# A shorter ring of gathered rows in the attention stage and in the last stage of a graph network kernel

### Which function is being tuned?

```python
# attention stage ("graph attention")
h = (x @ W).reshape(N, H, C)
e = a_src[src] + a_dst[dst]
e = jnp.where(e > 0, e, NEG_SLOPE * e)
m = jax.ops.segment_max(e, dst, num_segments=N)
ex = jnp.exp(e - m[dst])
denom = jax.ops.segment_sum(ex, dst, num_segments=N)
alpha = ex / (denom[dst] + 1e-16)
msg = h[src] * alpha[:, :, None]
out = jax.ops.segment_sum(msg, dst, num_segments=N)
...
# last stage: the same on the router's edges, then
w = jax.nn.softmax(topk_s, axis=-1)
for ei in range(NUM_EXPERTS):
    g = jnp.where(topk_i == ei, w, 0.0).sum(-1)
    hh = jax.nn.gelu(x @ W1[ei] + b1[ei], approximate=False)
    out = out + g[..., None] * (hh @ W2[ei] + b2[ei])
```

### What does the change do?

The ring holds five groups where it held eight in the attention stage, and six where it held ten in the last stage. Nothing else is changed; the semaphores of the ring and the condition on which POOL goes on follow from the constant.

```diff
 class Stage2:
-    ROWS = 8
+    ROWS = 5
...
 class Stage3:
-    ROWS = 10
+    ROWS = 6
```

### What did one profiled run look like?

The page is one execution under the profiler, slowest core; times in us unless marked ns, Lnnn a source line. Parts: engine busy times, 40 slices in busy tenths (PEclk is TensorE's granted clock), DMA queues, the critical chain, the costliest instruction groups (busy, mean ns, idle before and its releaser), DMA issues. The chain is left out here.

```text
span 4573.4 us, 65542 instructions
## 1 busy us (share of the span) xinstructions
PE 3626.8 (79%) x17779; PEld 2351.8 (51%) x17779; DVE 3186.4 (70%) x10005; ACT 2263.6 (49%) x4090; POOL 2800.9 (61%) x2880
## 2 busy tenths in 40 slices
PE   6797989999999999677788778865177777777776
PEld 6654566666666566444445445545144444444444
DVE  7675566555555555688888889876567677777776
ACT  7342223323232332357777775434366666666665
POOL 0174576666665500177777777764777777777774
PEclk9998999999999999889888989985598989998887
DMA  3333122111111100545555555644222222222221
GB/s 99 75 89 112 29 48 44 34 43 34 41 35 32 27 8 9 156 124 141 141 141 144 138 144 154 163 121 114 34 35 45 40 39 40 39 40 39 40 39 26
DMA packets 291725, 331.19 MB, mean 72 GB/s; under 512 B 80183, under 2 KB 246063, under 8 KB 291367
## 3 DMA queue, kind: packets, MB, share of 16 engines
q0 software_dynamic: 105328, 175.77, 18.7%
q1 hardware_dynamic: 186038, 151.23, 12.0%
HBM read 289.56 MB, written 30.77 MB: 70 GB/s over the span
## 5 line engine op out<-in xcount | busy, mean ns | idle before, releaser
L3084 POOL DMA_INDIRECT st_rows<-tabr,router_rsrc x1072 | 1030.2, 961 | 329.7 <-issue 320.3
L2437 POOL DMA_INDIRECT all_XT<-tab,graph_gsrc x880 | 854.6, 971 | 279.4 <-issue 249.2
L1455 POOL DMA_INDIRECT st_rows<-tab,graph_gsrc x748 | 734.5, 982 | 449.2 <-PE st_pe L1478 245.0
L1704 ACT ACTIVATE st_h<-st_ph,st_shift,st_scale 128x448 f32<-128x448 f32 x448 | 324.0, 723 | 675.0 <-PE st_ph L1566 674.7
L2467 PE MATMUL st_po<-all_XT,st_hot 128*128 128x264 f32 x1760 | 524.3, 448 | 78.7 <-DVE gat_sum L2657 77.1
L3129 PE MATMUL st_px<-all_XT,st_w 128*128 128x512 f32 (+2 forms) x832 | 424.2, 660 | 25.5 <-ACT st_hid L3189 25.1
L2467 PEld LDWEIGHTS st_po<-all_XT,st_hot 128*128 128x128 f32 x1760 | 340.6, 213 | 176.0 <-issue 83.8
L2657 DVE TENSOR_TENSOR gat_sum<-gat_sum,st_po 128x264 f32 x880 | 375.7, 427 | 71.5 <-PE st_po L2467 2.3
L3141 PE MATMUL st_py<-st_w,st_hid 128*128 128x256 f32 x1568 | 422.6, 416 | 0.9 <-ACT st_hid L3189 0.9
L3103 PE MATMUL st_pad<-st_adr,st_hott 128*128 x1072 | 68.2, 175 | 400.2 <-DVE st_zd L3255 387.9
L1579 PE MATMUL st_po<-all_XT,st_h 128*128 128x256 f32 x1568 | 370.9, 385 | 8.5 <-DVE all_X L1895 6.7
(11 more groups left out here) (519 smaller groups left out, 7206.3 us busy)
## 6 DMA issues: line engine op xcount, KB each, us to landing
st_bc<-drowr SPq DMA_DIRECT2D x268, 128.0 KB
st_bc<-drow SPq DMA_DIRECT2D x220, 128.0 KB
st_rows<-tabr,router_rsrc POOLq DMA_INDIRECT x1072
all_XT<-tab,graph_gsrc POOLq DMA_INDIRECT x880
st_xtb<-xtd SPq DMA_DIRECT2D x98, 128.0 KB
st_rows<-tab,graph_gsrc POOLq DMA_INDIRECT x748
tab<-gat_sum SPq DMA_DIRECT2D x7, 924.0 KB
xtd<-all_XT SPq DMA_DIRECT2D x49, 128.0 KB, 1.7
```

What stands on the lines that cost most here:

```text
L1455: g.indirect_dma_start(self.rows[:, b, u, :], None, self.R.tab0, bass.IndirectOffsetOnAxis(self.R.gsrc[:, t:t + 1], 0)).then_inc(self.s_ro ...
L1704: a.activation((self.h1, self.h2)[l][:, fb, h * HALF:(h + 1) * HALF], self.ph[:, m % 3, 0:HALF], ACT.Relu, bias=self.shift[:, l, i:i + 1], ...
L2437: g.indirect_dma_start(self.rows[:, b, u, :], None, self.R.tab1, bass.IndirectOffsetOnAxis(self.R.gsrc[:, t:t + 1], 0)).then_inc(self.s_ro ...
L3084: g.indirect_dma_start(self.rows[:, b, u, :], None, self.R.tabr, bass.IndirectOffsetOnAxis(self.R.rsrc[:, t:t + 1], 0)).then_inc(self.s_ro ...
```

### How fast was the old version?

| | |
|---|---|
| time, median of 3 | 4582.51 us (4582.25 to 4585.76) |
| profiled execution | 4575.13 us, span 4573.4 us |
| PE, DVE, ACT, POOL busy | 79%, 70%, 49%, 61% |
| gathers of the attention stage, on POOL | 880, 971 ns each on the mean |
| gathers of the last stage, on POOL | 1072, 961 ns each on the mean |
| attention stage, first gather to last logits | 1932.7 to 3069.7 us |
| last stage, first gather to last gather | 3170.6 to 4526.3 us |

### What was predicted before the run?

POOL's gathers bound the last stage; in the attention stage the other engines bound during the keys, then POOL's gathers at the end. Three groups of lost lead, 3 x 4 x 1.25 = 15.0 us, gave 4582.5 + 15 = 4597.5 us; predicted 4597, between 4591 and 4602.

### What happened to the run time?

The kernel needs nearly the same time, 0.28% more.

| | before | after |
|---|---|---|
| time, median of 28 runs each | 4581.75 us (4572.28 to 4585.76) | 4593.56 us (4585.80 to 4602.40) |
| ratio, 95% interval | | 1.0028 (1.0022 to 1.0034) |
| span of the profiled execution | 4573.4 us | 4589.7 us |

A forecast was written before the change was run, and what follows sets the result against it.

The forecast's parts named there:

- The main cause of the loss: Attention stage: POOL's lead saved in the ring is worth its full size; three groups fewer leave 15.0 us more gathers.
- The last stage costs nothing: Last stage: gathers bind, POOL starts at least 6.6 us after buffers free, so a ring of six costs nothing.
- The size, 15.0 us: Attention stage: three groups of four 1.25 us gathers remain, and the 15.0 us reach the kernel's end.
- the way to the other side: Attention stage: faster gathers or slack at its end hide loss; half lost 4590 us, all hidden 4582.5 us.
- During the keys nothing changes: Attention stage, keys: rows issued 27 us ahead; three iterations of 5.2 us less leave some 11 us.

### Why was the prediction right?

**The main cause of the loss.** A ring in which POOL runs ahead of the rest is a store of finished gathers. While the attention stage also forms keys, the other engines need 5.2 us a group and POOL 5.0 us, so POOL builds up a lead up to the size of the ring; behind the keys they need 4.5 us and eat the lead up, and the stage ends when POOL does. Three groups less of ring are three groups of gathers, 4 x 1.25 us each, that POOL still has to do. At its last wait for a buffer, 840.4 us into the stage in both kernels, POOL stood at group 162 before and at group 159 after. The stage grew from 1137.0 to 1150.5 us, and with the attention stage's ring of five alone the time rose by 14.4 us between the medians (10 to 22 us by the interval), so this ring carries the whole loss. That it is this lead, and not a price of a short ring as such, is shown by two kernels with all eight buffers: with POOL held to five groups ahead over the first 60 groups only, the time was 4582.1 us, as before (4581.7 us); held over groups 100 to 155 only, it was 4597.0 us.

**The last stage costs nothing: right.** The prediction read from the timeline that POOL starts a group at least 6.6 us after the buffer of the group six places back came free. With the last stage's ring cut to six alone the kernel took 4580.7 us against 4581.7 us before, a ratio of 0.9998 (0.9989 to 1.0007).

**The size, 15.0 us: right to within the measurement, high for the stage.** At the first gather of group 155 POOL stands 817.8 us into the stage against 801.9 us before, 15.9 us further back, about the 15.0 us of the sum. From there to the first gather of the last group it needs 324.8 us against 327.1 us, and gets 2.3 us back. Of these 1.8 us are shorter records of the gathers: 8 of them take over 1.05 us where 17 did. The other kernels in which POOL came to this point with less lead have 7 to 11 such gathers, those in which it came with the full lead 17 and 20; why they are fewer is not shown. The prediction had named gathers faster than 1.25 us as the way to the other side and worked out what a half of the loss hidden by them, and all of it, would give; it was a seventh. The time moved by 11.8 us between the medians and 12.8 us by the ratio, against 15 us forecast.

**During the keys nothing changes: right.** The prediction gave a margin of some 11 us between issue and use. From group 60 to group 150 it was 9.7 to 13.0 us, and the logits of group 150 came 807.6 us into the stage against 808.0 us. How near this was to breaking is shown by shorter rings in the attention stage: with four groups the margin was 5 to 7 us, the logits of group 150 came 809.7 us into the stage and the stage took 1156.4 us; with three groups VectorE waited for rows all through the keys and the stage took 1366 us.

**How the rows are to be read.** POOL's waits for a buffer of the attention stage's ring grew by 19.5 us in all, and none was longer than 2.1 us; nothing in them says which one costs. The wait that costs is another engine's, VectorE's for the rows behind the keys, and it grew by 13.7 us (25.0 to 38.7), close to what the stage lost. A gather's record ends before its rows have landed: the last logits start 3.15 us behind the end of the last record (3077.96 + 0.95 to 3082.06 us), held by the landing. The Trainium skill says the same of this kind of transfer ("Perfetto Trace Analysis", section "DMA Instruction — SWDGE (GPSIMD)": the profiler's end is when the last descriptor has been generated, not when the data has moved); by that rule, the trace agrees.

### What carries over to other kernels?

Size a ring by two questions, not one. Does a buffer come free early enough for its next use in the steady state (here in a ring of three groups it did not, at 229 us of stage, and in one of four it did, but for 1 to 2 us)? And does the producer bind in a later stretch of the same loop: then each further buffer that is full at the crossover saves one producer period, once (5 us here; three of them measured 13.5 us of stage), and the cut shows as a wait of the consumer hundreds of us after the place where the producer was stopped. A ring that is not filled by its producer can be shortened free of charge, and the timeline tells it beforehand: compare the start of group q with the release of group q minus the new size.

### What did the runs show of the hardware that was not expected?

The last stage, bound by POOL, took between 1355.7 and 1362.9 us from first to last gather in eight traces, with nothing changed in its order, and most of the difference sits in a handful of long gathers: 5.3 of the 7.2 us between the shortest and the longest. The timeline of the run with the last stage's ring at six, POOL and the VectorE work beside it:

```profile
4466.57 6.47 DVE L3357 SCALAR_TENSOR_TENSOR all_X<-all_XT,router_gate,all_X 128x256 f32 x16
...
4466.65 0.94 POOL L3084 DMA_INDIRECT st_rows<-tabr,router_rsrc  x1 [0.31 <-issue]
4467.89 1.21 POOL L3084 DMA_INDIRECT st_rows<-tabr,router_rsrc  x1 [0.30 <-issue]
4469.41 4.58 POOL L3084 DMA_INDIRECT st_rows<-tabr,router_rsrc  x1 [0.30 <-issue]
4474.30 0.94 POOL L3084 DMA_INDIRECT st_rows<-tabr,router_rsrc  x1 [0.30 <-issue]
```

A gather that usually takes 0.94 us takes 4.58 us and ends 0.95 us after a train of 16 VectorE instructions without a pause (4466.57 + 6.47 = 4473.04 us). So do the others: in the eight traces 35 gathers of this stage, its first 100 us aside, take over 1.3 us (up to 4.6 us). Each lies beside a train of 8 to 16 such instructions and ends 0.95 to 0.96 us after the train, so that a gather of the usual length has room just behind it. The Trainium skill ("SBUF — State Buffer", section "SBUF: two separate sides") says that a VectorE instruction with two SBUF inputs and a GpSimd operation that reads SBUF exclude each other, the first to start holding the shared ports for its whole length. These instructions read two tensors in SBUF, and that a gather is held up beside them agrees with that rule, but the gather at 4466.65 us ran beside the same train in its usual 0.94 us, and one instruction of the train lasts 0.4 us where the gather is 3.6 us longer than usual, so the rule as it stands does not give the lengths. No run here took the train away; that it is the cause was not tested.
